# First two weight pieces of a fused transformer layer multiplied whole in fp32, x loaded behind the first, its transposes inside the second product

### Which function is being tuned?

```python
# per batch entry: x 128x512, ctx 128x512, all fp32
x = x + L0_xattn(layernorm(x), ctx, mask, pos_bias, ln_weight, w_q, w_k, w_v, w_out)
x = x + L0_ffn(layernorm(x), weight)                 # int8-like 512x512 product
x = x + L1_xattn(layernorm(x), ctx, ctx, Wq, Wk, Wv, Wo)
x = x + L1_ffn(layernorm(x), lora_A, lora_B, W, bias, lora_weights)

def L0_xattn(hidden, kv, mask, position_bias, ln_weight, w_q, w_k, w_v, w_out):
    x = rmsnorm(hidden, ln_weight)
    h_q = (x @ w_q.T)  .reshape(b, 128, 32, 128)     # w_q, w_k, w_v: 4096x512
    h_k = (kv @ w_k.T) .reshape(b, 128, 32, 128)
    h_v = (kv @ w_v.T) .reshape(b, 128, 32, 128)
    score = softmax(h_q h_k^T + position_bias, masked)
    return hidden + (score h_v).reshape(b, 128, 4096) @ w_out.T
```

### Which lines change?

The keys and the values of group 0 are no longer split: like the keys of group 2 they are multiplied raw in fp32, each whole, once the piece has landed (new function `project_whole`). Their raw buffers are given back when the product is done, and ScalarE's and VectorE's work for these two pieces is gone. The load of x moves from ScalarE's queue, where it was issued first, to SyncE's queue between the keys and the values of group 0. The transposes of the normalised x stand behind the first quarter of the values' product, no longer in the middle of the keys'. ScalarE copies the keys of group 0 out before it makes xT_hi. In the loop over the groups 2 to 5 ScalarE copies the keys of the next group out before the exponentials, not behind them.

```diff
--- before.py
+++ after.py
@@ -57,8 +57,8 @@
 L0_PIECES = [p for p in PIECES if p[0] in "qkvo"]
 SPLIT_PIECES = PIECES
 DIRECT = ("wkv", 0)
-WHOLE = ("k", 2)
-QUARTERED = PIECES[0:6]
+WHOLE = [("k", 0), ("v", 0), ("k", 2)]
+QUARTERED = [p for p in PIECES[0:6] if p not in WHOLE]
 
 
 def hi_on(piece):
@@ -217,21 +217,21 @@
             return raw_in[i % N_RAW], 16 * (i // N_RAW + 1)
 
         def place(sems, engine_of, piece):
-            same = [p for p in SPLIT_PIECES if p not in QUARTERED + [DIRECT, WHOLE] and engine_of(p) == engine_of(piece)]
+            same = [p for p in SPLIT_PIECES if p not in QUARTERED + WHOLE + [DIRECT] and engine_of(p) == engine_of(piece)]
             return sems[engine_of(piece)], same.index(piece) + 1
 
         def hi_ready(piece):
             if piece in QUARTERED:
-                return quarter_hi, DC * (PIECES.index(piece) + 1)
+                return quarter_hi, DC * (QUARTERED.index(piece) + 1)
             return (w1_hi, DC) if piece[0] == "w1" else place(hi_sem, hi_on, piece)
 
         def lo_ready(piece):
             if piece in QUARTERED:
-                return quarter_lo, DC * (PIECES.index(piece) + 1)
+                return quarter_lo, DC * (QUARTERED.index(piece) + 1)
             if piece == DIRECT:
                 return kv_done, 1
-            if piece == WHOLE:
-                return done["k"], WHOLE[1] + 1
+            if piece in WHOLE:
+                return done[piece[0]], piece[1] + 1
             return place(lo_sem, lo_on, piece)
 
         def slot_free(piece):
@@ -282,6 +282,7 @@
 
             sp.dma_start(craw[:, :, :], ctxT).then_inc(c_in, 16)
             load(("k", 0))
+            sp.dma_start(y[:, :], x).then_inc(x_in, 16)
             load(("v", 0))
             load(("q", 0))
             sp.dma_start(mask8[:, :].bitcast(U32), mask).then_inc(mask_in, 16)
@@ -448,18 +449,15 @@
                 wait(act, done["o"], g - 1)
                 copy(aT[g % 2][0][:, :, :], pA[:, :].rearrange("p (u n) -> p u n", u=GH), a_hi)
 
-            act.dma_start(y[:, :], x).then_inc(x_in, 16)
             act.dma_start(row_b[0:1, :], lnw.unsqueeze(0)).then_inc(lnw_in, 16)
             act.wait_ge(c_in, 16)
             copy(cT[0][:, :, :], craw[:, :, :], c_hi)
-            hi(("k", 0))
+            evac_k(0)
             act.wait_ge(xt_done, 1)
             act.wait_ge(lnw_out, 1)
             for c in range(DC):
                 act.activation(xT[0][:, c, :], chunked(pS)[:, c, :], ACT.Copy, scale=lnw_col[:, c:c + 1])\
                     .then_inc(x_hi, 1)
-            hi(("v", 0))
-            evac_k(0)
             hi(("q", 0))
             evac_v(0)
             evac_kT(0)
@@ -499,8 +497,8 @@
             hi(("v", 3))
             for g in range(2, G - 2):
                 attn_hi(g - 1)
+                evac_k(g + 1)
                 exps(g)
-                evac_k(g + 1)
                 hi(("o", g - 1))
                 evac_q(g + 1)
                 evac_kT(g + 1)
@@ -614,7 +612,7 @@
 
             def project_quarters(bank, m, g, meanwhile):
 
-                w, first = weights((m, g)), DC * PIECES.index((m, g))
+                w, first = weights((m, g)), DC * QUARTERED.index((m, g))
                 stat, hi, lo = (xT, x_hi, x_lo) if m == "q" else (cT, c_hi, c_lo)
                 ready = DC if m == "q" else 1
                 pe.wait_ge(hi, ready)
@@ -629,6 +627,19 @@
                         meanwhile()
                 mm.then_inc(done[m], 1)
 
+            def project_whole(m, g, between):
+
+                bank, read = {"k": (pK, k_out), "v": (pV, v_out)}[m]
+                wait(pe, read, g)
+                pe.wait_ge(c_in, 16)
+                pe.wait_ge(*landed((m, g)))
+                for c in range(DC):
+                    mm = pe.matmul(bank[:, :], craw[:, c, :], source((m, g))[:, c * GC:(c + 1) * GC],
+                                   start=(c == 0), stop=(c == DC - 1))
+                    if c in between:
+                        between[c]()
+                mm.then_inc(done[m], 1)
+
             def project(m, g, meanwhile=None):
 
                 bank, read = {"k": (pK, k_out), "q": (pQ, q_out), "v": (pV, v_out)}[m]
@@ -747,8 +758,8 @@
                 pe.wait_ge(xn_done, 1)
                 transposes(pS, lambda c: xn[:, c * P:(c + 1) * P], xt_done)
 
-            project("k", 0, meanwhile=transpose_xn)
-            project("v", 0)
+            project_whole("k", 0, {})
+            project_whole("v", 0, {0: transpose_xn})
             transpose_k(0)
             project("q", 0)
             project("k", 1)
@@ -760,16 +771,7 @@
             transpose_k(1)
             project("v", 1)
             transpose_q(1)
-            pe.wait_ge(k_out, 2)
-            pe.wait_ge(*landed(WHOLE))
-            for c in range(DC):
-                mm = pe.matmul(pK[:, :], craw[:, c, :], source(WHOLE)[:, c * GC:(c + 1) * GC],
-                               start=(c == 0), stop=(c == DC - 1))
-                if c == 0:
-                    open_and_scores(1)
-                if c == 1:
-                    transpose_probs(0)
-            mm.then_inc(done["k"], 1)
+            project_whole("k", 2, {0: lambda: open_and_scores(1), 1: lambda: transpose_probs(0)})
             attend(0)
             for g in range(1, G - 1):
                 if g > 1:
@@ -994,7 +996,7 @@
             def split(piece):
                 if piece in QUARTERED:
                     for c, cols in enumerate(QUARTERS):
-                        dve.wait_ge(quarter_hi, DC * PIECES.index(piece) + c + 1)
+                        dve.wait_ge(quarter_hi, DC * QUARTERED.index(piece) + c + 1)
                         sub_hi(part(piece, 1)[:, cols], source(piece)[:, cols], part(piece, 0)[:, cols], quarter_lo)
                     return
                 if hi_on(piece) == "dve":
@@ -1031,7 +1033,6 @@
             sub_hi(cT[1][:, :, :], craw[:, :, :], cT[0][:, :, :], c_lo)
             dve.wait_ge(lnw_spread, 1)
             dve.tensor_copy(lnw_col[:, :], pA[:, 0:DC]).then_inc(lnw_out, 1)
-            split(("k", 0))
             dve.wait_ge(y_open, 1)
             dve.tensor_tensor(pY[:, :], y[:, :], h, ALU.add).then_inc(y_init, 1)
             dve.wait_ge(lnw_out, 1)
@@ -1039,7 +1040,6 @@
                 dve.wait_ge(x_hi, DC)
                 dve.scalar_tensor_tensor(xT[1][:, c, :], chunked(pS)[:, c, :], lnw_col[:, c:c + 1],
                                          xT[0][:, c, :].bitcast(F32), ALU.mult, ALU.subtract).then_inc(x_lo, 1)
-            split(("v", 0))
             split(("q", 0))
             dve.wait_ge(mask_in, 16)
             dve.tensor_scalar(mask_b[:, :], mask8[:, :], NEG, -NEG, ALU.mult, ALU.add).then_inc(mask_b_done, 1)
```

### What does the profiler show before the change?

One profiled execution on the slowest core, in us unless ns is written; L12 is line 12 of the kernel. 1 busy time (PEld: TensorE's weight loads), 2 busy tenths in 40 slices (PEclk: granted clock), 3 DMA queues, 4 the chain that ended last, 5 costly groups with the idle time before them and its releaser, 6 DMA issues.

```text
span 171.8 us, 2527 instructions; the slowest of 8 cores (169.4 to 171.8 us)
## 1 busy us (share of the span) xinstructions
PE 162.0 (94%) x884; PEld 129.2 (75%) x884; DVE 137.1 (80%) x189; ACT 125.0 (73%) x232; POOL 32.6 (19%) x41
## 2 busy tenths in 40 slices
PE   5967999999999999999999999999999887999993
PEld 2445888768887888888888888888886374999763
DVE  0488969489888889989989999968897798966282
ACT  2159879788959988996997987886988228893010
POOL 2220000000000500300300030400001999781010
PEclk9999999999999999999999999999999999999699
DMA  4999999999999999999999999999972000000001
GB/s 119 259 313 341 305 365 350 332 347 353 336 351 339 353 339 335 338 339 289 317 338 345 340 346 343 345 348 330 304 272 61 0 4 0 0 2 4 0 0 61
DMA packets 7789, 42.38 MB, mean 247 GB/s; under 512 B 1121, under 2 KB 1377, under 8 KB 3170
## 3 DMA queue, kind: packets, MB, share of 16 engines
q1 hardware_dynamic: 7632, 41.96, 73.0%
q10 hardware_dynamic: 146, 0.26, 0.5%
HBM read 41.96 MB, written 0.26 MB: 246 GB/s over the span
## 4 chain that ended last, share of the span: by engine, by line
PE 74%; DMA 12%; DVE 6%; ACT 3%; issue 2%; SPq 0%; DVEq 0%; ACTq 0%
DMA raw<-in_w 12%; PE pY L607 10%; PE pV L607 8%; PE pK L607 6%; PE pQ L607 6%; PE pX L650 4%; PE pS L676 4%; PE pQ L626 3%; PE pV L626 3%; PE pA L697 3%; PE pX L922 3%; PE pK L626 3%; PE pY L945 3%; DVE w_lo L992 2%; PE pT L650 2%
## 5 line engine op out<-in xcount | busy, mean ns | idle before, releaser
L992 DVE TENSOR_TENSOR w_lo<-raw,w_hi 128x2048 fp32r<-128x2048 f32 (+1 forms) x49 | 74.0, 1546 | 10.3 <-ACT w_hi L400 10.2
L400 ACT ACTIVATE w_hi<-raw 128x512 fp32r<-128x512 f32 (+1 forms) x55 | 67.6, 1267 | 9.7 <-DMA raw<-in_w 9.6
L364 POOL TENSOR_TENSOR pb<-pb,mb 128x512 f32<-128x512 f32 x5 | 8.5, 1700 | 91.0 <-DMA pb<-in_pos_bias 91.0
L355 POOL TENSOR_TENSOR w_lo<-raw,w_hi 128x512 fp32r<-128x512 f32 x12 | 15.0, 1275 | 3.8 <-ACT w_hi L400 2.0
L439 ACT ACTIVATE Pr<-S,nmax 128x128 f32<-128x128 f32 x32 | 12.4, 393 | 2.8 <-DVE nmax L1061 2.8
L327 POOL TENSOR_TENSOR rs<-ve,mhalf 128x1 f32<-128x1 f32 x4 | 2.2, 556 | 38.3 <-DVE ve L1014 38.3
L697 PEld LDWEIGHTS pA<-PT,V 128*128 128x128 f32 x60 | 7.9, 191 | 1.2 <-issue 0.5
L676 PEld LDWEIGHTS pS<-kT,qT 128*128 128x128 f32 x64 | 8.1, 192 | 0.6 <-ACT qT L400 0.4
L676 PE MATMUL pS<-kT,qT 128*128 128x128 f32 x64 | 8.4, 275 | 0.0
L607 PE MATMUL pY<-w_hi,aT_hi 128*128 128x512 f32 x28 | 8.3, 418 | 0.0
L697 PE MATMUL pA<-PT,V 128*128 128x128 f32 x60 | 8.0, 275 | 0.0
(11 more groups left out here) (289 smaller groups left out, 372.2 us busy)
## 6 DMA issues: line engine op xcount, KB each, us to landing
raw<-in_w SPq DMA_DIRECT2D x32, 1024.0 KB, 11.9
pb<-in_pos_bias SPq DMA_DIRECT2D x8, 256.0 KB, 12.3
spare<-in_ffn_w SPq DMA_DIRECT2D x1, 1024.0 KB, 13.0
raw<-in_wq SPq DMA_DIRECT2D x1, 1024.0 KB, 9.9
raw<-in_wo SPq DMA_DIRECT2D x1, 1024.0 KB, 8.1
raw<-in_w1T SPq DMA_DIRECT2D x1, 1024.0 KB, 6.5
raw<-in_wkv SPq DMA_DIRECT2D x1, 768.0 KB, 12.6
craw<-in_ctxT SPq DMA_DIRECT2D x1, 256.0 KB, 5.1
```

Source lines behind the costliest of these rows:

```text
L355: ins = pool.tensor_tensor(part(piece, 1)[:, c * n:(c + 1) * n], src[:, c * n:(c + 1) * n], part(piece, 0)[:, c * n:(c + 1) * n].bitcast(F ...
L364: pool.tensor_tensor(bias, bias, mb[:, :].unsqueeze(1).to_broadcast([P, GH, P]), ALU.add)\
L400: act.activation(dst, src, ACT.Copy).then_inc(said, 1)
L992: dve.tensor_tensor(dst, src, hi.bitcast(F32), ALU.subtract).then_inc(said, 1)
```

### What were the times without the change?

| what | value |
|---|---|
| time, median of 3 runs (lowest, highest) | 174.2 us (173.47, 175.88) |
| the profiled execution: time, span of its slowest core | 173.96 us, 171.8 us |
| spans of the 8 cores | 169.4 to 171.8 us |
| busy: TensorE, VectorE, ScalarE, GpSimd | 162.0, 137.1, 125.0, 32.6 us |
| TensorE busy in 0 to 10, 10 to 20, 20 to 30, 30 to 40 us | 6.92, 8.64, 10.00, 10.00 us |
| TensorE busy in 40 to 60, 60 to 100, 100 to 130, 130 to 172 us | 19.90, 40.00, 30.00, 36.50 us |
| DMA share in 60 to 100 us | 1.00, at 332 GB/s |
| 12 fp32r matmuls of the keys of group 1, in the chain that ended last | 2.72 us |
| wait of the transposes of the keys (L650) for Ksb from ScalarE, 24 to 140 us | 0.5 us, once |

### What happened to the run time?

The kernel now needs 11.0% more time.

The kernel takes 192.5 us (median of 4 runs, 191.82 to 193.39) against 174.0 us (median of 4 runs, 173.47 to 175.88): 18.5 us more. The ratio, taken from the executions whose two dies took about the same time, is 1.110, 95% interval 1.104 to 1.116. What differs from before is the clock that TensorE was granted.

The account below looks back on a forecast made before the run. TensorE, busy nearly throughout from 20 to 130 us, was taken as the bound: 0.65 us kept from the start and a wait of about 0.3 us removed gave 174.2 - 0.9 = 173.3 us, range 172.2 to 174.5 us.

Parts of the forecast that it names:

- TensorE's own work: Everything behind the transposes of the first queries: passes the kept 0.65 us on to the kernel's end.
- The start gains: Group 0's start: the queries' product begins near 17.4 us, 1.1 us earlier than the 18.5 us before.
- The first piece: First load at the start: lands near 8.8 us, about 0.8 us earlier than 9.6 us, with x behind it.
- An fp32 piece costs 3.44 us in place of 2.72 us: Keys' and values' products of group 0: raw fp32 costs TensorE 0.7 us more per piece, twice.
- Of the gain 0.65 us are kept: Behind the keys of group 1, landing at 19.9 us: the next transposes start at 23.4 us, not 24.08 us.
- The earlier copy of the keys in the loop: Loop over groups 2 to 5: copying the next group's keys out earlier removes one wait of about 0.3 us.
- The forecast gain of 0.9 us in all: Whole kernel: the time falls from 174.2 us by 0.9 us to 173.3 us.
- The rival that was named: Start: x lands only with the values near 13 us, queries start near 19.5 us, time 175.3 us; no separate chance given.

### Why was the prediction wrong: the products cost TensorE its clock?

**The main cause.** The granted clock of TensorE fell from 1.00 to 0.81. The step of the prediction that failed is the one that puts everything behind the start at the duration it had before: it kept 0.65 us of a better start, carried them to the end through "TensorE's own work", and took for granted that this work runs at the full clock on both sides of the change. On the cores that ran late the clock fell between 13.0 and 14.0 us, as the second fp32 product had just begun, and stayed at 0.81 until 172 to 174 us. From the transposes of the first queries to the first matmul of the second layer's queries, TensorE's matmuls follow each other with hardly a wait. This stretch took 114.5 us on a core of the same execution whose clock stayed at 1.00, and 131.7 us on all four cores at 0.81: 17.2 us more, of the 18.5 us that the kernel lost. The rest comes from the work behind it, at 0.81 for most of its length too, less what the start gains. In the stretch at 0.81 the 12 fp32r matmuls of a piece took 3.15 us in place of 2.72 us. The two cores that kept 1.00 and started on time took 169.2 and 169.9 us, the four at 0.81 took 188.8 to 191.3 us.

**What pulls the clock down is shown by undoing parts.** The clock fell in pairs of neighbouring cores, and one pair is enough to set the time. In the four executions of the change 12 of 16 pairs fell.

- With the two fp32 products kept and x loaded first again, three executions of four still took 192 to 193 us (7 of 16 pairs fell), so the load of x isn't the cause.
- With only the keys in fp32, in the first place, five of six took 193 us or more (9 of 24 pairs).
- With only the values in fp32, behind the split keys, ten of ten took less than 177 us (0 of 40 pairs).
- With the same fp32 passes multiplying a tile of zeros, four of four took less than 176 us (0 of 16 pairs).

These four ran on one chip, beside 13 executions of the kernel before without such a fall; which chip ran the change itself isn't on record. They show that fp32 passes on real data as the first real work of TensorE bring the fall, and that one such product is enough. Two more kernels ran on another chip. With identity matmuls between the fp32 passes nine of nine executions took less than 180 us, and with the split keys' product run without pauses between its quarters six of six took less than 179 us. That the packing of the fp32 passes counts, and unbroken fp32r work doesn't do it, is therefore likely but less sure: the change itself was not run on that chip, so how often it falls there isn't known. That this is a limit on the chip's current or power fits with the kernel on zeros; no trace here shows a current.

The Trainium skill, page "TensorE: Matmul & The Clock Gate", Part 1, tells of a peak-current limiter that takes a whole die to 13/16 of the clock once three of its cores run dense matmuls, depends on the data and isn't tripped by all-zero operands. This case agrees with the level (0.81), and it agrees on the data: zeros as the stationary operand alone, with real weights streamed, kept 1.00. It differs in who falls: here cores 2, 3, 4 and 5 fell while 0, 1, 6 and 7 of the same two dies stayed at 1.00, and in two executions with only the keys in fp32 it was a single pair. It differs also in what is enough: the kernel before has TensorE busy for 99% or more of 40 to 130 us on all eight cores, and its profiled execution kept 0.99 to 1.00. On these points the measurement decides.

**Point by point.**

- The start gains, the queries' product begins near 17.4 us: right. It started at 17.46 us on core 6 and at 16.99 us on core 7, before at 17.47 to 19.42 us over the eight cores. The first piece was forecast at 8.8 us; cores 2 and 5 waited for it until 9.07 and 9.18 us. x landed at 9.7 us, as forecast; xn started at 12.22 us and took 0.48 us, so it was there at 12.7 us, forecast 12.8 us.
- An fp32 piece costs 3.44 us in place of 2.72 us: right at the full clock. On core 3 the keys' product began at 9.21 us and the values' right behind it at 12.64 us, 3.43 us later.
- Of the gain 0.65 us are kept behind the keys of group 1, and the transposes of the first queries, which follow their product, begin at 23.4 us: right in kind, but the cores differ by more than the gain. The keys landed at 20.17 us on core 6, forecast 19.9 us, and these transposes began at 24.05 us on core 6 and at 23.07 us on core 7. In the kernel on zeros, which has the same start at the full clock, seven cores began them at 22.96 to 23.79 us (median 23.26), against 23.18 to 25.00 us (median 24.16) before.
- They are carried to the end: right at the full clock. Core 6 was 0.95 us earlier than before at these transposes, 0.96 us at the first matmul of the second layer's queries and 1.0 us at the end. This is the step that failed at 0.81: a stretch bound by TensorE passes on what the start gains, and it also loses 15% of its own 114.5 us.
- The earlier copy of the keys in the loop takes away a wait of about 0.3 us: right. Before, the transposes of the keys waited 0.3 to 0.5 us once on cores 0, 3 and 5; in the change this wait is on none of the eight.
- The forecast gain of 0.9 us in all can't be read from the change, as every execution of it had slow cores. It is borne out by neighbours: the kernel with only the values in fp32 and the new order in the loop was 0.8 us faster, and seven cores of the kernel on zeros needed 169.1 to 169.9 us, against 169.4 to 171.8 us before.
- The rival that was named, x landing only with the values and a time of 175.3 us: it didn't come, x was early enough. The rival that happened, a lower clock, had no place in the sum, and a result slower by over 2% had a chance of 3% for any reason.

**What stays open.** It isn't known why one fp32 product in the first place is enough and one in the second is not. The first follows identity matmuls, the second follows fp32r matmuls on real data, so the step in load differs, but so does the place in time. Whether it needs all eight cores at work wasn't tried. Which pairs fall isn't explained: in the change cores 6 and 7 ran the same two products within a microsecond of the others and kept 1.00. The fall isn't the change's alone either: one of 14 executions of the kernel before, on the chip of the last two kernels, took 195.3 us with two pairs down, and three of 13 on the other chip had one pair at a mean of 0.95 to 0.97 and took 177.4 us. The change makes frequent what was rare.

### What carries over to other kernels?

Where TensorE sets the time on all eight cores, its granted clock is a term of the sum: a change in what it multiplies at the start (fp32 passes in place of fp32r, packed where they had pauses) can cost 15% of everything behind it, far more than the microseconds it saves. Before such a piece is believed, look at the clock of every core over several executions, and if it has fallen, try the same work in second place: the values in fp32 behind split keys gave a gain of 0.8 us without the fall. Diluting the passes also kept the clock, on another chip, but that kernel was 0.8% slower than the one before. A kernel that has two levels of time without any change in its waits asks for the view of the clock first.

### What did the runs show of the hardware that was not expected?

- The clock fell to 0.81 within half a microsecond and stayed down for over 150 us, through the same work that before ran at 1.00 for its whole length. On core 2 it came back between 173 and 174 us, while TensorE was fully busy with small matmuls.
- It fell in pairs of neighbouring cores (0 and 1, 2 and 3, 4 and 5, 6 and 7): in all 13 executions, of four kernels, in which a core's mean was below 0.9, both cores of its pair were. One to four pairs fell.
- At 0.81 the fp32r matmuls lost 16% (3.15 us for 2.72 us), half an fp32 piece 21% (2.28 us for 1.88 us) and four transposes 17% (0.70 us for 0.60 us); so the cost of the lower clock must be read from the kind of matmul and not from the ratio of the clocks.
- On cores 0 and 1 of the kernel after, the 7 identity matmuls at the start took 3.17 us in place of 1.68 us and the keys' fp32 product 5.09 us in place of 3.67 us, at a granted clock that reads 1.00. They ended at 173.9 and 173.8 us, some 4 us behind cores 6 and 7, and yet far ahead of the cores at 0.81. Of core 0's 3.9 us behind core 6, 2.3 us are there at the transposes of the first queries (26.38 against 24.05 us) and 2.3 us still at the second layer's queries; the last 1.6 us come behind them, where its granted clock is 0.67 from 162 to 166 us. Core 7 of the kernel before shows the same slow start (3.05 us for the 7 identity matmuls), so it isn't the change's doing.
